# All tiles turned by TensorE in a fused attention and FFN layer on eight cores

**Profile.** One profiled execution on the slowest core, in us unless ns is written; L12 is line 12 of the kernel. 1 busy time (PEld: TensorE's weight loads), 2 busy tenths in 40 slices (PEclk: granted clock), 3 DMA queues, 4 the chain that ended last, 5 costly groups with the idle time before them and its releaser, 6 DMA issues.

```text
span 903.1 us, 16115 instructions; the slowest of 8 cores (894.8 to 903.1 us)
## 1 busy us (share of the span) xinstructions
PE 860.7 (95%) x5997; PEld 410.6 (45%) x6094; DVE 331.5 (37%) x567; ACT 260.3 (29%) x483; POOL 131.3 (15%) x138
## 2 busy tenths in 40 slices
PE   6599999999999999899999999999999999999998
PEld 2264445444554554344444444444444444444443
DVE  3433674674587356364621212121212111111111
ACT  1552248527824651255431111111111100000000
POOL 4020110222111113333003111111100000000000
PEclk9799999999999999899999999999999999999999
DMA  9996633664455339995229946446532002232222
GB/s 180 208 170 106 141 71 94 154 129 118 118 142 118 105 90 145 170 155 123 56 74 123 123 60 80 42 66 82 71 34 24 1 1 106 104 116 94 94 94 94
DMA packets 135516, 92.00 MB, mean 102 GB/s; under 512 B 115088, under 2 KB 115344, under 8 KB 135440
## 3 DMA queue, kind: packets, MB, share of 16 engines
q0 software_dynamic: 59264, 31.70, 27.4%
q1 hardware_dynamic: 76176, 59.26, 26.2%
HBM read 85.40 MB, written 19.40 MB: 116 GB/s over the span
## 4 chain that ended last, share of the span: by engine, by line
PE 83%; DMA 8%; DVE 4%; issue 3%; ACT 2%; POOL 0%; DVEq 0%; SPq 0%; ACTq 0%; POOLq 0%
PE p_r L590 33%; PE p_r L602 18%; PE p_r L482 8%; PE p_r L570 6%; PE p_r L469 6%; PE p_r L394 6%; DMA s_xr<-xs 3%; DMA x2d<-s_xr 2%; DMA s_yT<-s_y 2%; DMA s_wgu<-wui 1%; DVE s_st L614 1%; PE p_s L538 1%; PE p_b L482 1%; PE p_b L521 1%; PE p_s L394 1%
## 5 line engine op out<-in xcount | busy, mean ns | idle before, releaser
L590 PE MATMUL p_r<-s_x2T,s_wgu 128*128 128x512 bf16 x1502 | 330.4, 379 | 6.1 <-ACT s_act L882 1.9
L590 PEld LDWEIGHTS p_r<-s_x2T,s_wgu 128*128 128x128 bf16 x1536 | 149.4, 98 | 183.7 <-issue 4.6
L602 PE MATMUL p_r<-s_wd,s_hff 128*128 128x512 bf16 x752 | 165.1, 379 | 2.0 <-DVE s_hff L767 1.1
L767 DVE SCALAR_TENSOR_TENSOR s_hff<-p_r,s_act 128x512 bf16<-128x512 f32 x96 | 66.3, 691 | 246.2 <-PE p_r L590 219.7
L882 ACT ACTIVATE s_act<-p_r 128x512 f32<-128x512 f32 x96 | 57.0, 597 | 230.9 <-PE p_r L590 229.9
L602 PEld LDWEIGHTS p_r<-s_wd,s_hff 128*128 128x128 bf16 x768 | 75.1, 98 | 92.0 <-issue 1.6
L775 DVE TENSOR_TENSOR s_x<-p_r,s_x 128x512 f32<-128x512 f32 x32 | 22.1, 692 | 144.9 <-PE p_r L602 144.9
L1048 POOL TENSOR_TENSOR s_xr<-s_xr,s_bw 128x1024 f32<-128x1024 f32 x16 | 34.0, 2127 | 237.6 <-DMA s_xr<-xs 237.5
L469 PE MATMUL p_r<-s_wv,s_xT 128*128 128x512 bf16 x278 | 65.7, 381 | 1.2 <-ACT s_e L812 0.7
L570 PE MATMUL p_r<-s_wo,s_yT 128*128 128x512 bf16 x250 | 60.1, 391 | 5.4 <-DMA s_yT<-s_y 5.1
L394 PE MATMUL p_r<-s_wg,s_xT 128*128 128x512 bf16 x225 | 56.2, 393 | 1.0 <-issue 0.8
(11 more groups left out here) (106 smaller groups left out, 672.5 us busy)
## 6 DMA issues: line engine op xcount, KB each, us to landing
s_xr<-xs SPq DMA_DIRECT2D x16, 512.0 KB, 4.7
x2d<-s_xr SPq DMA_DIRECT2D x16, 512.0 KB, 5.7
s_x<-x2d SPq DMA_DIRECT2D x16, 512.0 KB, 3.2
out<-s_x SPq DMA_DIRECT2D x15, 512.0 KB, 2.7
s_x<-xs SPq DMA_DIRECT2D x14, 512.0 KB, 5.4
s_wgu<-wgi POOLq DMA_DIRECT2D x24, 256.0 KB, 6.4
s_wgu<-wui POOLq DMA_DIRECT2D x24, 256.0 KB, 7.3
s_wd<-wdi POOLq DMA_DIRECT2D x8, 768.0 KB, 10.3
```

Source lines behind the costliest of these rows:

```text
L590: mm = t.matmul(p_ring[b][:], s_wgu[wgu_of(hc)[0]][:, at_w + TILE * j:at_w + TILE * (j + 1)], s_x2T[t4][:, 512 * j:512 * (j + 1)], start=( ...
L602: mm = t.matmul(p_ring[b][:], s_hff[hc][:, TILE * ts:TILE * (ts + 1)], s_wd[:, D * hc + 512 * hf:D * hc + 512 * (hf + 1)], start=(hc == 0) ...
L767: v.scalar_tensor_tensor(s_hff[hc][:, 512 * t4:512 * (t4 + 1)], p_ring[bank[(*st, 0)]][:], SCL * SCL, s_act[i % 2][:], ALU.mult, ALU.mult) ...
```

**Starting point.**

| what | value |
|---|---|
| median of 3 runs | 902.05 us |
| the profiled execution's own time | 904.77 us |
| its span on the slowest core | 903.1 us |
| TensorE matmul busy | 860.7 us (95%) |
| VectorE busy | 331.5 us (37%) |
| ScalarE busy | 260.3 us (29%) |
| GpSimd busy | 131.3 us (15%) |
| DMA packets, of them under 512 B | 135516, 115088 |
| DMA bytes moved | 92.00 MB |

**Computes.**

```python
def attn(x):                      # x: (1, 16384, 1024), 16 heads of 64
    q, k, v = heads(x @ Wq.T), heads(x @ Wk.T), heads(x @ Wv.T)
    a = sigmoid(heads(x @ Wg.T))
    def step(h, inp):             # state (B, H, 64, 64) over the tokens
        q_t, k_t, v_t, a_t = inp
        h = a_t[..., None] * h + k_t[..., None] * v_t[..., None, :]
        return h, einsum('bhd,bhde->bhe', q_t, h)
    y = scan(step, 0, (q, k, v, a))
    return (layernorm(y) * gamma + beta) @ Wo.T
def ffn(x):                       # int32 weights, 3072 hidden, scale 1/127
    return (silu(x @ wg.T) * (x @ wu.T)) @ wd.T
x = x + attn(layernorm(x))
x = x + ffn(layernorm(x))
```

**Patch.** All turns go to TensorE: eight 128x128 transposes into one PSUM bank read as bf16, copied out in one instruction by VectorE or ScalarE. The second normalised rows are turned before they are stored to DRAM, and come back by plain loads. The gate weights lie in DRAM by column halves, with loads of rows between the halves, and the order of the head is new. The gate and up weights of the FFN lie in DRAM so that each partition reads one run. Late FFN tiles of hidden chunks 0 and 1 come last of theirs, and each down projection waits only for its own token quarter. gamma and beta share the columns of one pass through Wo, and two small transfers copy the halves across the partitions.

```diff
-    late = [(hc, 3) for hc in range(F_EARLY)]
+    late = [(hc, 3) for hc in (*range(2, F_EARLY), 0, 1)]
 # order(): the head
-    out += [("ln1", 0), ("ln1", 1), ("warm", 30), ("n1", 0), ("T", 0, 0), ("T", 0, 1)]
-    out += [("n1", 1), ("T", 1, 0), ("T", 1, 1), ("G4",), ("ln1", 2), ("ln1", 3)]
...
+    out += [("ln1", 0), ("ln1", 1), ("warm", 30, 7), ("n1", 0), ("T", 0, -1), ("warm", 7, 7)]
+    out += [("n1", 1), ("T", 1, -1)]
+    out += [("G", 0, 0), ("ln1", 2), ("G", 1, 0), ("n1", 2), ("ln1", 3), ("T", 2, -1), ("warm", 4, 7)]
+    out += [("L", 0, 0), ("n1", 3), ("G", 2, 0), ("L", 1, 0), ("T", 3, -1), ("warm", 4, 1)]
+    out += [("ln1", 4), ("G", 3, 0), ("L", 2, 0), ("n1", 4), ("G", 0, 1), ("L", 3, 0), ("ln1", 5)]
+    out += [("T", 4, -1), ("G", 1, 1), ("L", 0, 1), ("n1", 5), ("G", 2, 1), ("L", 1, 1)]
+    out += [("T", 5, -1), ("G", 3, 1), ("L", 2, 1), ("G", 4, 0), ("L", 3, 1), ("G", 4, 1)]
+    out += [("L", 4, 0), ("G", 5, 0), ("L", 4, 1), ("G", 5, 1), ("L", 5, 0), ("ec", 0)]
...
 # order(): the windows
-            counts = [(3, 2, 2, 0, 1)] * 4
+            counts = [(3, 2, 1, 0, 2)] * 4
 # the last group
-            counts = [(3, 4, 0, 0, 0)] * 4
+            counts = [(3, 3, 0, 0, 1)] * 4
...
-            out += take(queue, n[0])
+            out += take(queue, 1)
+            if w + 1 < NW:
+                out.append(("KT", w + 1, w))
+            out += take(queue, n[0] - 1)
             out.append(("B", w))
-            if w + 2 < NW and i != 2:
-                out.append(("kt", w + 2))
             out += [("x2t", r) for r in rows.get(w, ())]
             out += take(queue, 1)
-            out.append(("ry", w))
-            out += take(queue, n[1] - 1)
+            out += [("Y", w, w), ("ry", w)]
+            out += take(queue, 1)
+            if w >= 3:
+                out.append(("X2", w - 1, w))
+            out += take(queue, n[1] - 2)
...
+            if w + 7 < NW:
+                out.append(("T", w + 7, w))
...
+    def by_scalar(kind, at_w):
+        return kind == "Y" if at_w >= TB[-1] else at_w >= 0 and place(at_w) >= 2
 # TensorE
+            elif kind == "Y":
+                r = st[1] - 2
+                t.wait_ge(a_y, 2 * (r + 1))
+                b = ring((*st, 0))
+                for q in range(8):
+                    mm = t.transpose(as_turned(b)[:, TILE * q:TILE * (q + 1)],
+                                     s_y[:, TILE * q:TILE * (q + 1)], c_id)
+                mm.then_inc(pe_ty, 1)
+                busy[b] = (ty, r + 1)
...
-                for i in range(4):
-                    hf = i % 2
-                    lhs = s_bb if i < 2 else s_gb
+                for hf in range(2):
...
-                    t.wait_ge(v_hff, 4 * NHC)
+                if ts % 4 == 0 and hf == 0:
+                    t.wait_ge(v_hff, f_at[(NHC - 1, ts // 4)] + 1)
 # SyncE
-                sy.dma_start(out=s_yT[:].rearrange("p (q c) -> p q c", c=TILE), in_=s_y[:],
-                             transpose=True).then_inc(yt_in, 16)
...
 # GpSimd's queue
         for hf in range(2):
-            g_.dma_start(
-                out=s_wg[:].rearrange("p (i e) -> p i e", i=8)[:, 4 * hf:4 * hf + 4, :],
-                in_=wgT.ap()[512 * hf:512 * (hf + 1), :].rearrange("(i p) e -> p i e", p=TILE)).then_inc(
-                    w_in[f"wg{hf}"], 16)
-        for w in range(2, NS):
-            g_.dma_start(out=s_xs[w][:], in_=xs.ap()[TILE * w:TILE * (w + 1), :]).then_inc(x_in[w], 16)
+            g_.dma_start(out=s_wg[:, 4096 * hf:4096 * (hf + 1)],
+                         in_=wgT.ap()[TILE * hf:TILE * (hf + 1), :]).then_inc(w_in[f"wg{hf}"], 16)
+            for w in range(2 + 2 * hf, 4 + 2 * hf):
+                g_.dma_start(out=s_xs[w][:], in_=xs.ap()[TILE * w:TILE * (w + 1), :]).then_inc(x_in[w], 16)
...
+                if hc < F_EARLY:
+                    g_.wait_ge(pe_ty, st[2] - 1)
...
-                    g_.dma_start(
-                        out=s_wgu[slot][:, at_w:at_w + D].rearrange("p (i h) -> p i h", i=8),
-                        in_=w.ap()[:, TILE * hc:TILE * (hc + 1)].rearrange(
-                            "(i p) h -> p i h", p=TILE)).then_inc(wgu_in[slot], 16)
+                    g_.dma_start(out=s_wgu[slot][:, at_w:at_w + D],
+                                 in_=w.ap()[TILE * hc:TILE * (hc + 1), :]).then_inc(wgu_in[slot], 16)
```

More of the change, by code:

```diff
@@ L90, in order @@
     p0, p1 = projections(0), projections(1)
-    k0 = [u for u in p0 if u[0] == "K"]
-    out += [("ln1", 0), ("ln1", 1), ("warm", 30), ("n1", 0), ("T", 0, 0), ("T", 0, 1)]
-    out += [("n1", 1), ("T", 1, 0), ("T", 1, 1), ("G4",), ("ln1", 2), ("ln1", 3)]
[L94 to L110, removed]
@@ L111, in order @@
-    out += late + [("ec", 1)]
-    out += [u for u in p1 if u[0] == "K"]
-    out += [("KT", 0, 0), ("KT", 0, 1), ("KT", 1, 0), ("KT", 1, 1)]
+    out += [("ln1", 0), ("ln1", 1), ("warm", 30, 7), ("n1", 0), ("T", 0, -1), ("warm", 7, 7)]
[3 more added lines that the diff above has]
+    out += [("ln1", 4), ("G", 3, 0), ("L", 2, 0), ("n1", 4), ("G", 0, 1), ("L", 3, 0), ("ln1", 5)]
@@ L114, in order @@
+    out += [("T", 4, -1), ("G", 1, 1), ("L", 0, 1), ("n1", 5), ("G", 2, 1), ("L", 1, 1)]
+    out += [("T", 5, -1), ("G", 3, 1), ("L", 2, 1), ("G", 4, 0), ("L", 3, 1), ("G", 4, 1)]
+    out += [("L", 4, 0), ("G", 5, 0), ("L", 4, 1), ("G", 5, 1), ("L", 5, 0), ("ec", 0)]
+    out += [("K", 0, 0), ("K", 0, 1), ("L", 5, 1)]
+    out += [("K", 0, p) for p in range(2, 8)]
+    out += [("K", 1, p) for p in range(8)] + [("ec", 1)]
+    out += [("KT", 0, -1), ("KT", 1, -1)]
     out += [u for u in p0 if u[0] == "V"]
@@ L115, in order @@
     rest = [u for u in p1 if u[0] == "Q"]
-    out += [("A", 0), ("kt", 2)] + take(rest, 1) + [("ln1", 6), ("n1", 6)] + take(rest, 1)
-    out += [("A", 1), ("kt", 3)] + take(rest, 1) + [("ln1", 7), ("n1", 7)] + take(rest, 1)
+    out += [("A", 0)] + take(rest, 1) + [("ln1", 6), ("n1", 6)] + take(rest, 1)
+    out += [("A", 1)] + take(rest, 1) + [("KT", 2, -1), ("ln1", 7), ("n1", 7)] + take(rest, 1) + [("T", 6, -1)]
     out += [("V", 2, 0), ("V", 2, 1), ("vs", 2), ("wo",), ("xr", 2), ("xr", 3)]
@@ L119, in order @@
     rest += [u for u in p1 if u[0] == "V" and u[1] != 2]
+    out += take(rest, 2)
     for j in range(8):
-        out += take(rest, 1) + [("wm", j)] + take(rest, j % 4 == 3)
+        out += take(rest, 1) + [("wm", j)]
         if j in (2, 5):
             w = 8 + j // 3
-            out += [("ln1", w), ("n1", w)]
+            out += [("ln1", w), ("n1", w), ("T", w - 1, -1)]
     out += rest
@@ L144, in order @@
             out.append(("A", w))
-            out += [("wgu", hc) for hc in weights.get(w, ())]
-            out += take(queue, n[0])
+            out += [("wgu", hc, w) for hc in weights.get(w, ())]
+            out += take(queue, 1)
+            if w + 1 < NW:
+                out.append(("KT", w + 1, w))
+            out += take(queue, n[0] - 1)
             out.append(("B", w))
-            if w + 2 < NW and i != 2:
-                out.append(("kt", w + 2))
             out += [("x2t", r) for r in rows.get(w, ())]
             out += take(queue, 1)
-            out.append(("ry", w))
-            out += take(queue, n[1] - 1)
+            out += [("Y", w, w), ("ry", w)]
[3 more added lines that the diff above has]
+            out += take(queue, n[1] - 2)
             if w + 8 < NW:
@@ L161, in order @@
             out.append(("ln2", w))
-            out += take(queue, n[4])
+            out += take(queue, 2 if w == NW - 1 else 1)
+            if w + 7 < NW:
+                out.append(("T", w + 7, w))
+            out += take(queue, n[4] - 1)
             out.append(("n2", w))
-            if w + 2 < NW and i == 2:
-                out.append(("kt", w + 2))
             if w + 2 < NW:
@@ L168, in order @@
         out += queue
+    out.append(("X2", NW - 1, NW - 1))
     out += [("F", hc, t4, k) for hc, t4 in late for k in "gu"]
@@ L189, in __init__, with saw @@
         self.last = (sem, 0)
-    def saw(self, sem):
-        self.n[sem.name] = self.n.get(sem.name, 0) + 1
+    def saw(self, sem, n=None):
+        self.n[sem.name] = n or self.n.get(sem.name, 0) + 1
         self.last = (sem, self.n[sem.name])
@@ L206, in build_program @@
     betT = nc.dram_tensor("betT", [TILE, 8], F32, kind="ExternalInput")
-    wgi = nc.dram_tensor("wgi", [D, HID], I32, kind="ExternalInput")
-    wui = nc.dram_tensor("wui", [D, HID], I32, kind="ExternalInput")
+    wgi = nc.dram_tensor("wgi", [HID, D], I32, kind="ExternalInput")
+    wui = nc.dram_tensor("wui", [HID, D], I32, kind="ExternalInput")
     wdi = nc.dram_tensor("wdi", [HID, D], I32, kind="ExternalInput")
@@ L262, in build_program @@
     s_gb = at("s_gb", D, BF16, 170)
-    s_bb = at("s_bb", D, BF16, 172)
+    s_gm = at("s_gm", D, F32, 193)
     s_xs = [s_x[0], s_x[1], s_xr[0], s_xr[1], at("s_xs4", D, F32, 170), at("s_xs5", D, F32, 174)]
@@ L276, in build_program @@
     s_act = [at(f"s_act{i}", 512, F32, 203 + 2 * i) for i in range(2)]
```

(262 more changed lines are left out.)

10 lines of the change are left out of this document (4 added, 6 removed).

**Outcome.** Slower: a run takes 1.1% more time than it did.

The changed kernel takes 912.1 us (911.83 to 912.68), against 902.2 us before: the ratio is 1.011, 95% interval 1.0089 to 1.0132, so slower by 1.1%.

The account below looks back on a forecast made before the run. TensorE, busy 95% of the span, was taken to bound the kernel. 902 + 27 - 3.5 - 12 - 9 - 2 = 902.5 us, put at 900 us, 8 in 10 between 888 and 912.

Parts of the forecast that it names:

- this trade: On TensorE: 60 turns add 27 us, against savings in gamma and beta, head, y's transfer and FFN; sum 902.5 us.
- The price of the turns: 60 turns of 128 x 1024 moved from DMA to TensorE, 0.45 us each, adding 27 us.
- Reordering the head: First 45 us: gate weights by column halves with rows between them, 12 us back of 18 us idle and the slow clock.
- The transfer of y and the slow clock at its end: 5.1 us of waits for y's turn, and 4.4 us idle at 0.91 in 360 to 400 us: about 9 us back.
- One pass for gamma and beta: Gamma and beta in one pass save 16 matmuls of 512 columns on TensorE, 3.5 us.
- 3.4 us for the FFN: Late FFN tiles and long weight runs, forecast to give perhaps 2 us.
- the other side: Each of 60 turns also waits 0.2 us for its copy, 12 us, ending near 912 us; slower by over 0.3%: 0.38.
- The final shift: From the sum of 902.5 to 900 us, as the head's slow clock may give back a little more than counted.

**Why the prediction was wrong.**

The forecast was 900 us, nearly a draw with the 902 us before: 27 us added by turns, 26.5 us removed elsewhere. The kernel took 912.1 us.

**The main cause of the slower time** is that 60 turns were put on the engine that already sets the end, and cost it more than the waits that they removed. Doing each of them once more cost 25.7 us; and with the turns given back to DMA, in a version in which GpSimd's additions no longer run beside VectorE's scaling of Wo, the kernel took 891.6 us against 906.75 us with them on TensorE. So the turns gave back about 10 us of the 25.7. Without the turns, and with the additions moved, the rest of the change makes the kernel 1.4% faster than before. The forecast had this trade, and by itself it did not make the forecast fail.

**The price of the turns was right.** 60 x 0.45 = 27 us was forecast, 25.7 measured.

**The gains were about right too**, as far as the stages of the two traces show; no run took these parts of the change apart. Reordering the head was to give 12 us: the first tile of K for windows 2 to 5 starts 11.3 us earlier. The transfer of y and the slow clock at its end were to give 9 us. Of the turns, 31 lie between A of window 2 and A of window 10, 13 from there to A of window 14 and 9 from there to A of window 17; at 0.45 us each these are 14.0, 5.9 and 4.1 us, while the stages grew by 12.8, 0.4 and 2.3. So what was removed there comes to 1.2 + 5.5 + 1.8 = 8.5 us. One pass for gamma and beta has 16 matmuls instead of 32, 3.5 us less. Behind the last window's A, 3 turns and a gain of 2.0 us leave 3.4 us for the FFN, against 2 forecast.

**The step that failed is that the sum held no term for a new wait:** it took the one pass for gamma and beta as 3.5 us saved, with nothing against it. The forecast named new waits only as the other side, as 0.2 us on each of 60 turns, which would have made 912 us. That this figure was met is luck, as nothing of that kind came: in the changed kernel TensorE waits 0.7 us in all for copies of y. The wait that came is one of 4.5 us. The one-pass form moved the gamma row from PSUM to SBUF; from there VectorE's scaling clashes with GpSimd's additions and takes up to 2617 ns instead of 746 (before, the two ran side by side at 747 ns at most; no run changed the home alone), and a turn of rows, which now stands in TensorE's queue, waits for the normalisation behind that. With GpSimd's two additions moved behind the scaling the kernel took 906.75 us, 5.3 us less. The changed code shows where to look: the second operand of the scaling got a new home, and the forecast read only 16 matmuls saved.

The Trainium skill states this clash: "SBUF — State Buffer", section "Who interferes with whom", says that a VectorE instruction with both inputs in SBUF contends with GpSimd's reads for a port pair that is held for a whole instruction, and that one with at most one SBUF input, outside the two-port modes, does not. The traces agree on both counts: up to 2617 ns beside the additions with both in SBUF, at most 747 ns with one in PSUM. By that rule the time would have been forecast slower.

The sum against the two traces bears out that this is the step. Their spans differ by 7.2 us, where the terms of the forecast add up to 0.5. The stage with the new wait, from K of windows 2 to 5 to A of window 2, grew by 5.0 us, where its 4 turns (1.8 us) and the saved pass (3.5) would have made it 1.7 shorter. That is 6.7 us, all of the difference, and the wait with its slow clock is 6.3 of them.

**Two smaller steps.** The final shift from the sum of 902.5 to 900 us, for a slow clock in the head that "may give back a little more", did not come: the head gave back 11.3 us and not the 12 counted. And the rows came from an execution of 904.77 us, 2.6 us above the median, so waits read there were set against a base that did not hold all of them.

The Trainium skill, "VectorE: DVE Perf Modes", section "Rules for kernel authors", advises TensorE for a turn of 128x128 where the target may be PSUM. The measurement decides otherwise for this kernel: with TensorE busy 95% of the span, the move cost 15.2 us net (about 17 by the ratios to the kernel before).

**What to carry to other kernels.**

Work moved onto the engine that sets the end is paid in full, so set it against the waits it removes before anything else; here 25.7 us were paid for about 10. When a change moves an operand between PSUM and SBUF, look for what the other engines do at that moment, since the same instruction took up to 3.5 times as long here (2617 against 746 ns). And when transfers are judged, compare the cores: with GpSimd's additions moved in both, the kernel with DMA transposes spreads from 878.6 to 889.4 us over the cores, the one without from 904.0 to 906.2, and the slowest sets the time.

**What the runs showed of the hardware.**

One instruction of VectorE's scaling went from 746 to as much as 2617 ns while GpSimd ran two additions that took 5.13 us together; they took 4.40 us before. After a single wait of 4.5 us TensorE's 16 matmuls took 4.72 us instead of 3.45; with the additions moved, which left 0.8 us of that wait, the kernel took 5.3 us less. In the two runs with the turns given back to DMA, 13 waits of TensorE of 1.0 to 4.1 us without a releaser in the profile stood on 11 of the 16 cores, most of them between 355 and 376 us, and each ended 1.3 to 1.6 us after a 16 KB packet of the `instruction` DMA queue; that TensorE waited for its instructions there is likely, and no run tested it.
